# Layer 0's six weight splits on GpSimd issued at tick −29 instead of ticks −19 and −1

### What does this kernel compute?

```
x = x + 0.5 * ternary_ffn(layernorm(x))          # first stage ("in")
x = x + eight_layers(layernorm(x))               # linear attention + gelu FFN, 8 layers
x = x + 0.5 * ternary_ffn(layernorm(x))          # last stage ("out")
```

### What was edited?

Both ticks become −29. Ahead of tick −29, GpSimd issues the three QKV splits and W1's splits 0 to 2, behind `rms` of tile 4 and ahead of `rms` of tile 5. Eight powers of the first stage (`rms` 5 to 7 and `rstd_c` 3 to 7) and all `x_low` follow them. Split 3 of W1 stays at tick 0. No instruction is added or removed.

```
-TICK_QKV, TICK_W1 = -19, -1
+TICK_QKV, TICK_W1 = -29, -29
```

### What did one profiled run look like?

One profiled execution on the slowest core, in us unless ns is written; L12 is line 12 of the kernel. 1 busy time (PEld: TensorE's weight loads), 2 busy tenths in 40 slices (PEclk: granted clock), 3 DMA queues, 4 the chain that ended last, 5 costly groups with the idle time before them and its releaser, 6 DMA issues.

```text
span 934.3 us, 14522 instructions
## 1 busy us (share of the span) xinstructions
PE 865.6 (93%) x4043; PEld 613.2 (66%) x4043; DVE 813.2 (87%) x3333; ACT 795.5 (85%) x1138; POOL 441.9 (47%) x561
## 2 busy tenths in 40 slices
PE   3999358999999999999999999999999999995898
PEld 2899235666666666666666666666666666653797
DVE  6477456999999999999999999999999999967553
ACT  3685477999999999999999999999999999742873
POOL 3242702455555555455555555555555445433221
PEclk8799678999999999999999999999999999995999
DMA  5000100000000000000000000000000000000011
GB/s 151 1 1 1 33 1 1 9 1 15 20 1 15 1 21 1 14 13 9 1 15 12 9 4 12 20 1 15 1 12 1 1 1 0 1 1 0 13 34 46
DMA packets 19518, 12.05 MB, mean 13 GB/s; under 512 B 1160, under 2 KB 18288, under 8 KB 19440
## 3 DMA queue, kind: packets, MB, share of 16 engines
q1 hardware_dynamic: 19440, 11.13, 4.1%
HBM read 9.03 MB, written 2.10 MB: 12 GB/s over the span
## 4 chain that ended last, share of the span: by engine, by line
DVE 64%; PE 19%; issue 7%; ACT 6%; POOL 2%; DMA 0%; SPq 0%; DVEq 0%; ACTq 0%; POOLq 0%
DVE z L859 16%; DVE st L845 10%; PE bank L542 6%; DVE phi_k L982 5%; DVE x_fm L1069 5%; DVE kvf L993 4%; DVE phi_q L972 4%; DVE mv L852 4%; DVE e L965 4%; DVE vf L1034 3%; PE bank L556 3%; DVE x_hi L1077 3%; PE bank L392 3%; DVE y L1042 2%; PE bank L529 2%
## 5 line engine op out<-in xcount | busy, mean ns | idle before, releaser
L1300 POOL TENSOR_TENSOR x_lo<-x_fm,x_hi 128x512 fp32r<-128x512 f32 x120 | 155.5, 1305 | 261.0 <-DVE x_hi L1077 261.0
L493 PE MATMUL bank<-h,w 128*128 128x512 f32 x512 | 260.5, 593 | 0.0
L737 ACT ACTIVATE h<-bank,par 128x512 f32<-128x512 f32 x256 | 167.1, 693 | 11.7 <-PE bank L400 10.6
L859 DVE TENSOR_SCALAR z<-bank,mv,rstd 128x128 f32<-128x128 f32 x512 | 169.4, 403 | 8.4 <-POOL rstd L1292 8.2
L398 PE MATMUL bank<-x_hi,w_hi 128*128 128x512 f32 x256 | 151.6, 592 | 1.6 <-ACT h L737 1.6
L1292 POOL TENSOR_TENSOR rstd<-ve,minus_half 128x4 f32<-128x4 f32 x128 | 132.7, 1037 | 10.7
L398 PE MATMUL bank<-x_hi,wqkv_hi 128*128 128x512 f32 x192 | 107.6, 560 | 17.0 <-DVE phi_q L972 10.0
L845 DVE BATCH_NORM_STATS2 st<-bank 128x6 f32<-128x128 f32 x512 | 113.3, 285 | 1.0 <-PE bank L392 0.9
L392 PEld LDWEIGHTS bank<-ident,y 128*128 128x128 f32 x512 | 62.4, 141 | 59.9 <-ACT x_fm L753 23.4
L400 PE MATMUL bank<-x_hi,w_lo 128*128 128x512 f32 x256 | 101.1, 395 | 0.0
L399 PE MATMUL bank<-x_lo,w_hi 128*128 128x512 f32 x256 | 100.9, 394 | 0.0
(11 more groups left out here) (101 smaller groups left out, 1797.3 us busy)
## 6 DMA issues: line engine op xcount, KB each, us to landing
x_tm<-in_x SPq DMA_DIRECT2D x8, 256.0 KB, 3.8
raw_w<-in_W SPq DMA_DIRECT2D x8, 256.0 KB, 2.7
w<-in_W SPq DMA_DIRECT2D x8, 256.0 KB, 2.8
out<-x_tm SPq DMA_DIRECT2D x8, 256.0 KB, 2.3
raw_qkv<-in_Wk SPq DMA_DIRECT2D x8, 64.0 KB, 1.8
raw_qkv<-in_Wq SPq DMA_DIRECT2D x8, 64.0 KB, 2.0
raw_qkv<-in_Wv SPq DMA_DIRECT2D x8, 64.0 KB, 1.9
wo<-in_Wo SPq DMA_DIRECT2D x8, 64.0 KB, 2.5
```

What stands on the lines that cost most here:

```text
L493: mm = pe.matmul(m.ps_o[:, :], m.w2[T.weights][:, c, :], m.h[:, T.par, c, :], start=c == 0, stop=c == FC - 1)
L737: act.activation(m.h[:, T.par, c, :], m.ps_h[c % 2][:, :], ACT.Gelu_apprx_tanh, bias=column(m, B1, T.layer, c, FC)).then_inc(s.gelu_h[T.pa ...
L859: last = dve.tensor_scalar(dst[:, j, :], src(j), mv[:, j, 0:1], scale[:, j:j + 1], ALU.subtract, ALU.mult)
L1300: pool.tensor_tensor(m.x_lo[:, T.slot, :], m.x_fm[:, T.slot, :], m.x_hi[:, T.slot, :].bitcast(F32), ALU.subtract).then_inc(done, 1)
```

### What were the times without the change?

| | |
|---|---|
| median of 3 runs | 934.0 us (932.17 to 934.82) |
| the profiled execution: its time | 936.12 us |
| the profiled execution: span from first to last instruction | 934.3 us |
| mean granted TensorE clock | 0.956 of 2.4 GHz |
| busy: TensorE, VectorE, ScalarE, GpSimd | 93%, 87%, 85%, 47% of the span |

### What was predicted before the run?

GpSimd was taken as the bound from 104 to 110 us, TensorE being full nearly everywhere else after the first slice. Terms −5.93 + 0.30 = −5.6 us, from the 934.0 us median to 928.4 us; range 925.6 to 931.4.

### Faster or slower?

Run time went down by 0.54%.

The changed kernel takes 928.15 us (median of 5 runs, 927.35 to 929.01) beside 932.94 us for the kernel before (5 runs): a ratio of 0.9946, 95% interval 0.9931 to 0.9961, so 5.0 us faster, 3.6 to 6.4. Run again beside the later experiments, it took 927.99 against 935.18 us, a ratio of 0.9914 (0.9901 to 0.9927), by which it is 8.0 us faster (the medians lie 7.2 apart). The two intervals do not overlap, so two ratios that differ by 0.3% do not tell two kernels apart. One execution, the first of the kernel with all six splits at tick −26, was a slow one of 4951.21 us and is in no ratio or table. The forecast was 5.6 us, 928.4 us. The profiled execution took 929.01 us with a span of 927.2, 7.1 us shorter than the span of before; not all of that is the change's, as the timelines show.

A forecast was written before the change was run, and what follows sets the result against it.

The forecast's parts named there:

- The gap: TensorE's idling before the first projection: with QKV splits done early, the projection starts 5.93 us earlier.
- the 0.2 us named as an end: First projection on TensorE: pipelined matmuls may let it begin up to 0.2 us before the turn's recorded end.
- The splits in tick −29: GpSimd's queue: six splits cost 4.61 us inside a 6.36 us wait, ending 1.75 us before the power; cost 0.
- one hold of 0.45 us: VectorE's sum of squares held by one split subtraction; 0.15 us slack leaves +0.30 us on the first stage.
- My estimate by that rule: VectorE's normalisations after the splits: three or so held, up to 3 x 0.45 us more, sum about −4.3 us.
- SyncE's queue: Layer 1's QKV loads move from 110.11 to about 69 us, W1's from 113 to near 108.6; cost 0.
- The layers: All layers start 5.6 us earlier, and the shift carries to the end.
- More through the clock: First projections might run at TensorE's higher clock level, adding 1.7 us of gain: 926.7 us; chance 0.12.
- Paid back on VectorE: Seven VectorE instructions held by splits cost 3.05 us, leaving −2.9: 931.1 us; chance 0.10 of 930 or above.
- Slower through the clock: A hole in TensorE's first stage near 75 us lowers its clock, losing 9.6 us: 943.6 us; chance 0.04.
- No change: Something else ends the gap before the first projection, or the filling layers swallow the shift: 934.0 us; chance 0.08.
- rival 2: Gain partly paid back by splits holding VectorE, up to 3.05 us: 931.1 us; chance 0.10 of 930 or above.

The follow-up runs named there:

- all six splits at tick −26: QKV and W1 splits moved behind the first stage's last power, ahead of the low parts, against the kernel before: 0.9932, again 0.9927 (929.13 us).
- the QKV splits alone: Only the three QKV splits moved to tick −29, W1's kept at tick −1, against the kernel before: 927.88 us, ratio 0.9926.
- W1 alone: Only W1's three splits moved to tick −29, QKV's left behind the low parts, against the kernel before: 934.17 us, ratio 0.9995.
- behind five low parts: QKV splits at tick −22, after five of the eight low parts, W1's at tick −1, against the kernel before: 931.41 us, ratio 0.9957.

### Why was the prediction right?

**The gap.** Forecast 5.93 us, measured 7.01 − 0.74 = 6.27, the same in both traces of the changed kernel and with the QKV splits alone. The difference is the 0.2 us named as an end, and a little more: the projection starts 0.35 us before the turn's recorded end (103.43 against 102.69 + 1.09). The three events that it waits for were the right ones, and each was seen to end last: the splits with W1 alone and behind five low parts, the first low part at tick −26, the turn in the changed kernel. ScalarE was free, if barely:

```profile
104.44 0.60 ACT L783 ACTIVATE x_hi<-bank 128x512 fp32r<-128x512 f32 x1
105.16 0.69 ACT L692 ACTIVATE e<-bank,par 128x512 f32<-128x512 f32 x1
```

Its first item of the layers, on the timeline of ACT in the changed kernel, starts 0.12 us after its last of the first stage, 1.73 us after the projection's start.

**The splits in tick −29.** Forecast: no power held back, shown by the 1.14 us that are left of the gap. On VectorE the sum was right, +0.30 us forecast, +0.35 measured (the turn of tile 7 is 37.83 us behind the power instead of 37.48), but not by the step I named, and so by luck. I had one hold of 0.45 us for the sum of squares, with the splits over before the normalisations. The sum of squares took 0.08 us longer, the small instruction behind it 0.10, and it held GpSimd instead: the cast that started 0.17 us after it took 1.29 us instead of 0.29. So the splits ran on to 71.05 + 0.46 = 71.51, past the start of the normalisations at 70.74, and these took 1.36 us instead of 1.11. That is 0.43 us in all, of which 0.35 reached the turn of tile 7. This is the rule of the Trainium skill, SBUF — State Buffer, Who interferes with whom, that the second to issue blocks; the trace of the changed kernel agrees for a VectorE instruction with two SBUF inputs, with the 1.29 us cast, which no row of before showed. My estimate by that rule, 1.35 us on the normalisations, was too high: they lost 0.25. With three splits, in the runs of QKV or W1 alone, nothing reached the normalisations.

**SyncE's queue** moved as said and cost nothing that shows: the changed kernel issues the first QKV load of layer 1 at 68.22 us, W1's at 108.20.

```profile
68.22 0.33 SPq L348 DMA_DIRECT2D raw_qkv<-in_Wk  x1
...
108.20 0.33 SPq L352 DMA_DIRECT2D raw_w<-in_W  x1
```

**The layers.** The lead of 5.92 us at the projection is 6.01 at the 61st power: it carries. In the second trace it is 5.94 and 6.55, with the QKV splits alone 6.25 and 6.30, behind five low parts 5.24 and 4.12, so such a lead is sure to about a us only. The two terms as measured, −6.27 + 0.35, make −5.9 us; the two ratios, 5.0 and 8.0, lie too far apart to tell 5.6 from 5.9.

**The rivals.** More through the clock: the first projections ran at the lower level still, 0.43 us from matmul to matmul (104.00 to 104.43), so not there. Paid back on VectorE: 0.35 us, not 3.05 (that sum gives 931.1 us; the 931.4 at the range's upper end is 0.3 more than the text of rival 2 gives). Slower through the clock: the clock between 73 and 97 us is 0.93 as before. No change: excluded by both intervals. The second measurement of the pair, 0.9914, lies on the far side of the forecast: 926.0 by the 934.0 us that the forecast started from, inside its range.

### What carries over to other kernels?

When one engine's queue holds both an urgent product and several that are needed later, look at which of its items the waiting engine really needs, and move the urgent one ahead of the rest into an idle gap that the trace shows; items that nobody waits for (W1's splits) bring nothing there and can cost a hold. Then ask what ends next: here the turn was through 6 us before the queue was, so no more than that could be had. And compare two traces from the last event that both programs share, since up to it they can differ by over a microsecond.

### What was not expected of the hardware?

GpSimd and VectorE hold each other by single instructions in both directions: a cast of 0.29 us took 1.29 beside a VectorE addition of 128x1024 (two inputs in SBUF; the prediction named this as possible, but left it out of its sum), and a rounding of 0.69 us took 1.71 among low parts, while the eight low parts took 10.32 us with that rounding and the start of the work behind it among them, against 9.87 in the changed kernel, where only four small normalisations ran among them. And the way to the power ahead of the splits, the same program in all these kernels, took from 64.82 to 66.08 us in the traces, with more or fewer stretches at the lower clock level: over a microsecond that belongs to no change.
